# A fused layer kernel: first means on TensorE, attention units in rising and falling sizes with mask and denominators on TensorE, eight residual slots in the down projection

## The diff under test

Projections: the x columns of the first token block come first, with wk loaded beside the ring into the room of wq; their column sums are 16 matmuls with a matrix of ones on TensorE, where before the mean went through memory. The lists put wq's first block and rows 2 earlier, and the four evictions of a job come after the first four items of the list. Attention: units run in sizes 1, 3, 5, 7, 8, 6, 4, 2 for each head; the mask is added by one more matmul, 128 in all; the reciprocals of the denominators are put on a diagonal by VectorE and spread by one float32 matmul with ones per unit, where they went through memory; blocks 0 and 1 of K and V have two places, blocks 2 to 7 one; a weight load is issued two sums ahead, and sums are spread by another rule. Down: eight residual slots in the room of the h loads where there were four, and four weight slots where there were three.

```diff
-    out = [rows[0] + w[0] + xs[0] + [("T", 0)] + w[1]]
+    out = [xs[0] + w[0] + rows[0] + w[1] + [("T", 0)]]
...
         if j == 0:
-            it = rows[1] + sums(3) + xs[1] + [("T", 1)]
-        elif j == 1:
-            it = w[2] + sums(3)
-        elif j in (2, 3, 4, 6, 8):
+            it = rows[1] + w[2] + xs[1] + [("T", 1)]
+        elif j in (1, 2, 3, 4, 6, 8, 10):
             it = sums(8)
         elif j in (5, 7):
-            it = w[2 + (j - 3) // 2] + sums(4)
+            it = w[3 + (j - 5) // 2] + sums(4)
         elif j == 9:
-            it = w[5] + sums(4)
-        elif j == 10:
-            it = rows[2] + sums(4)
+            it = w[5] + rows[2]
         elif j == 11:
-            it = sums(1) + xs[2] + rows[3]
+            it = xs[2] + rows[3]
...
-SIZES = (8, 1, 7, 2, 6, 3, 5, 4)
-SIZES_B = (5, 4, 6, 3, 7, 2, 8, 1)
-UNITS = [(g, nb - 1) for g in range(4) for nb in (SIZES if g % 2 == 0 else SIZES_B)]
+
+UNITS = [(g, nb - 1) for g in range(4) for nb in (1, 3, 5, 7, 8, 6, 4, 2)]
...
-RING = 40
...
+RING = 60
...
-        first = min(S_END[n] + LEAD, S_END[min(n + 1, NU - 1)])
-        last = S_END[min(n + 1, NU - 1)]
+        last = F_END[min(n + 1, NU - 1)]
+        first = min(F_END[n] + LEAD, last)
         for p in range(total):
             want = first + min(last - first, -(-(last - first) * (p * 5) // (total * 4)))
-            while s < want:
-                yield ("S", s) + flat[s]
+            while f < want:
+                yield ("S", s) + flat[f]
+                f += 1
+                s += 1
+            if p == total - 1:
+                yield ("D", s, n)
                 s += 1
             yield ("T", m, n, p // 4, p % 4)
             m += 1
...
+            if it[0] != "T" and it[:2] != ("W", 0):
...
+        if it[:2] == ("W", 0):
+            return (wqh, wql)[it[2] // 2][:, (it[2] % 2) * 4096:(it[2] % 2 + 1) * 4096].bitcast(F32)
...
+                while ev and x + 1 >= 5 - len(ev):
                     yield ev.pop(0)
...
-                    late.append((ring_done[0] + 6, ("M", it[1])))
+                    if it[1]:
+                        late.append((ring_done[0] + 6, ("M", it[1])))
...
+            if it[:2] == ("W", 0):
+                SY.dma_start(out=rslot(it), in_=d_wk[it[2] * 128:(it[2] + 1) * 128, :]).then_inc(w0_in[it[2]], 16)
+                continue
...
-                VE.wait_ge(mean_in, 16 * (t + 1))
+                if t:
+                    VE.wait_ge(mean_in, 16 * t)
+                elif q == 0:
+                    VE.wait_ge(mean_mm, 1)
+                    VE.tensor_scalar(mbc[:, :], pj[7][:, :], float(1.0 / DM), None, op0=OP.mult)
+                    VE.drain()
...
+        for q in range(4):
+            it = ("X", 0, q)
+            TE.wait_ge(raw_in[ring_no[it] % 4], raw_count(it))
+            for a in range(4):
+                last = TE.matmul(pj[7][:, :], ones[:, :], rslot(it)[:, a * 512:(a + 1) * 512],
+                                 start=(q == 0 and a == 0), stop=(q == 3 and a == 3))
+        last.then_inc(mean_mm, 1)
         for j, job in enumerate(JOBS):
...
+    def place(g, b):
+
+        return b + 2 if b >= 2 else b + 2 * (g % 2)
+
+    def kv_in(sem3, g, b):
+
+        return (sem3[g % 2], g // 2 + 1) if b < 2 else (sem3[2], g + 1)
+
+    def k_load(g, b0, b1):
+        if b0 and g:
+            SY.wait_ge(a_s, S_END[8 * g - 2])
+        elif g >= 2:
+            SY.wait_ge(a_s, S_END[8 * g - 9])
+        p0 = place(g, b0) * 128
...
-            SY.dma_start(out=d_rd[n, :].rearrange("(h p) -> p h", p=128),
-                         in_=rden[:, (n % 2) * 8 + 4:(n % 2) * 8 + 8],
-                         allow_slow_non_contiguous=True).then_inc(den_out, 16)
-            SY.wait_ge(den_out, 16 * (n + 1))
-            if n >= 2:
-                SY.wait_ge(o_f, n - 1)
-            SY.dma_start(out=dbc[:, (n % 2) * 512:(n % 2 + 1) * 512],
-                         in_=d_rd[n, :].partition_broadcast(128)).then_inc(den_in[n % 2], 16)
-            if n >= 1:
-                o_store(n - 1)
-            if n + 3 < NU and n >= 1:
+        k_load(0, 0, 2)
+        SY.dma_start(out=of[:, :], in_=d_mask).then_inc(cst_in, 16)
+        q_load(1)
+        k_load(0, 2, 8)
+        v_load(0, 0, 2)
+        q_load(2)
+        q_load(3)
+        v_load(0, 2, 8)
+        k_load(1, 0, 2)
+        v_load(1, 0, 2)
+        for n in range(1, NU + 1):
+            g = n // 8
+            if n + 3 < NU:
                 q_load(n + 3)
-            if n % 8 == 0 and n >= 8 and g < 3:
-                kv_load(g + 1)
-        o_store(NU - 1)
+            if n % 8 == 6 and g < 3:
+                k_load(g + 1, 2, 8)
+            o_store(n - 1)
+            if n % 8 == 7 and g < 3:
+                v_load(g + 1, 2, 8)
+            if n % 8 == 1 and 1 <= g < 3:
+                k_load(g + 1, 0, 2)
+                v_load(g + 1, 0, 2)
...
+            if h == 0 and b in (0, 2):
+                done, count = kv_in(k_in, g, b)
+                TE.wait_ge(done, 16 * count)
...
+            if b < i:
+                TE.matmul(out, ql, kh, start=False, stop=True).then_inc(a_s, 1)
+            else:
+                TE.matmul(out, ql, kh, start=False, stop=False)
+                TE.matmul(bank[:, :], idb[:, :], mask[:, :], start=False, stop=True).then_inc(a_s, 1)
+
+        def denominators(s, n):
+            TE.wait_ge(a_den, n + 1)
+            TE.wait_ge(a_ev, s - 2)
+            TE.matmul(s_ps[s % 3][:, :], ones[:, :], diag[:, :], start=True, stop=True).then_inc(a_s, 1)
...
+            VE.tensor_scalar(dst, s_ps[s % 3][:, :], 1.0, NEG, op0=OP.mult, op1=OP.max,
+                             accum_out=cmx[:, mc:mc + 1]).then_inc(a_ev, 1)
             if b == i:
-                VE.tensor_tensor(dst, s_ps[s % 3][:, :], mask[:, :], op=OP.add).then_inc(a_ev, 1)
-                VE.wait_ge(a_ev, s + 1)
-                VE.tensor_scalar(dst, dst, 1.0, NEG, op0=OP.mult, op1=OP.max, accum_out=cmx[:, mc:mc + 1])
                 VE.drain()
                 m0 = mc - i
                 VE.tensor_reduce(nbias[:, (n % 2) * 4 + h:(n % 2) * 4 + h + 1], cmx[:, m0:m0 + i + 1], axis=AX,
                                  op=OP.max, negate=True).then_inc(a_bias, 1)
-            else:
-                VE.tensor_scalar(dst, s_ps[s % 3][:, :], 1.0, NEG, op0=OP.mult, op1=OP.max,
-                                 accum_out=cmx[:, mc:mc + 1]).then_inc(a_ev, 1)
+
+        def spread(s, n):
+            VE.wait_ge(a_s, s + 1)
+            VE.tensor_copy(dbc[:, :], s_ps[s % 3][:, :]).then_inc(a_ev, 1)
...
-                VE.wait_ge(den_out, 16 * (n - 1))
             if np_ == 2:
                 VE.tensor_tensor(rden[:, c:c + 4], den[:, c:c + 4], den[:, c + 4:c + 8], op=OP.add)
                 VE.drain()
-                VE.reciprocal(rden[:, c + 4:c + 8], rden[:, c:c + 4]).then_inc(a_den, 1)
+                VE.reciprocal(rden[:, c + 4:c + 8], rden[:, c:c + 4])
             else:
-                VE.reciprocal(rden[:, c + 4:c + 8], den[:, c:c + 4]).then_inc(a_den, 1)
+                VE.reciprocal(rden[:, c + 4:c + 8], den[:, c:c + 4])
+            VE.drain()
+            for h in range(4):
+                last = VE.tensor_scalar(diag[:, h * 128:(h + 1) * 128], id32[:, :], rden[:, c + 4 + h:c + 5 + h], None,
+                                        op0=OP.mult)
+            last.then_inc(a_den, 1)
...
             VE.wait_ge(a_pv, t_end(n))
-            VE.wait_ge(den_in[n % 2], 16 * (n // 2 + 1))
-            if n >= 2:
-                VE.wait_ge(o_lo, n - 1)
-            VE.tensor_tensor(of[:, (n % 2) * 512:(n % 2 + 1) * 512], o_ps[n % 2][:, :],
-                             dbc[:, (n % 2) * 512:(n % 2 + 1) * 512], op=OP.mult).then_inc(o_f, 1)
-
+            VE.wait_ge(a_ev, D_AT[n] + 1)
+            if n >= 1:
+                VE.wait_ge(o_lo, n)
+            else:
+                VE.wait_ge(mask_set, 2)
+            VE.tensor_tensor(of[:, :], o_ps[n % 2][:, :], dbc[:, :], op=OP.mult).then_inc(o_f, 1)
+
+        VE.tensor_copy(idb[:, :], id16[:, :]).then_inc(mask_set, 1)
         VE.wait_ge(cst_in, 48)
+        VE.tensor_copy(mask[:, :], of[:, :]).then_inc(mask_set, 1)
...
             sl = abw[:, (a % 2) * 2048:(a % 2 + 1) * 2048]
             SE.wait_ge(ab_in[a % 2], 16 * (a // 2 + 1))
             SE.activation(sl, sl, AF.Abs, accum_out=wacc[:, 128 + a:129 + a]).then_inc(abs_done, 1)
-            if a >= 1 and a + 1 < 64:
-                abs_load(a + 1)
+            if a + 2 < 64:
+                abs_load(a + 2)
...
-            if m % 8 == 5 and n_ab[0] < 64:
+            elif 8 * n_ab[0] <= m and n_ab[0] < 64:
                 abs_sum()
...
-    draw = sb(dctx, "draw", 3 * 2048, F32)
+    draw = sb(dctx, "draw", 4 * 2048, F32)
     dq = sb(dctx, "dq", 3 * 2048, F16)
-    xd = sb(dctx, "xd", 4 * 512, F32)
+    xd = hraw
...
-            if r >= 4:
-                SY.wait_ge(out_st[r % 4], 16 * (r // 4))
-            SY.dma_start(out=xd[:, (r % 4) * 512:(r % 4 + 1) * 512],
```

(118 more changed lines are left out.)

52 lines of the change are left out of this document (16 added, 36 removed).

## The computation

```python
x = x + attention(layernorm(x), wq, wk, wv, wo)     # 16 heads of 128, 4 K/V heads, causal softmax
x = x + ffn(layernorm(x), w_gate, w_up, w_down)     # inner width 8192

def _quant_weight(w):
    scale = jnp.mean(jnp.abs(w)) + EPS
    return jnp.clip(jnp.round(w / scale), -1.0, 1.0), scale
def _quant_act(x):
    s = jnp.max(jnp.abs(x), axis=-1, keepdims=True) / 127.0 + EPS
    return jnp.clip(jnp.round(x / s), -128.0, 127.0), s
def _qlinear(x, w):
    (wq, ws), (xq, xs) = _quant_weight(w), _quant_act(x)
    return jnp.einsum('bsi,oi->bso', xq, wq) * xs * ws
# ffn(x) = _qlinear(silu(_qlinear(x, w_gate)) * _qlinear(x, w_up), w_down)
```

## The kernel as it stood

| What | Value |
|---|---|
| median of 3 runs | 4306.14 us |
| the profiled execution's own time | 4319.98 us |
| its span on the slowest core (core 3); the fastest core | 4318.1 us; 4121.4 us |
| busy: PE, PEld, DVE, ACT, POOL | 85%, 41%, 52%, 44%, 7% |
| mean granted TensorE clock of that core | 0.941 |
| attention transposes, L662, 128x128 float32 | x2304, mean 284 ns |
| first product's wait for GpSimd's low half of x, L527 | 66.2 us, once |
| PE idle in 3925 to 4318 us (down), 393 less 344.70 busy | 48.3 us |
| chain that ended last | PE 54%, DMA 24%, DVE 9%, issue 5%, ACT 4% |

### One profiled run, no edit

How to read it: one execution, slowest core, us unless ns; L and a number is a source line. 1 busy time by engine, 2 the same in 40 slices (tenths; PEclk the granted TensorE clock), 3 DMA queues, 4 the chain that set the end, 5 groups by cost and what they waited for, 6 DMA issues and landing times.

```text
span 4318.1 us, 52566 instructions; the slowest of 8 cores (4121.4 to 4318.1 us)
## 1 busy us (share of the span) xinstructions
PE 3673.6 (85%) x17674; PEld 1788.9 (41%) x17674; DVE 2228.0 (52%) x3468; ACT 1890.7 (44%) x2100; POOL 323.2 (7%) x164
## 2 busy tenths in 40 slices
PE   3799897988968888877888859987999999578998
PEld 1344343433434445544454424433444444233443
DVE  5201142333047676655676643126888888575333
ACT  2433322333446666545565431016777777341000
POOL 2300132333100000000000000000000000000000
PEclk9899998999989999989999879998999999799999
DMA  7866698888754664563445165425666666397444
GB/s 220 224 212 195 197 221 182 232 219 220 245 141 74 89 113 81 100 103 71 65 82 90 18 201 81 68 49 200 218 221 212 222 214 221 124 330 243 162 150 145
DMA packets 226212, 697.00 MB, mean 161 GB/s; under 512 B 75424, under 2 KB 124704, under 8 KB 159904
## 3 DMA queue, kind: packets, MB, share of 16 engines
q1 hardware_dynamic: 216736, 626.53, 51.2%
q10 hardware_dynamic: 9216, 67.11, 8.5%
HBM read 609.58 MB, written 83.99 MB: 161 GB/s over the span
## 4 chain that ended last, share of the span: by engine, by line
PE 54%; DMA 24%; DVE 9%; issue 5%; ACT 4%; POOL 2%; SPq 1%; another core or an unknown queue 1%; DVEq 0%; ACTq 0%; POOLq 0%
PE gyz L1219 10%; PE gxw L1219 8%; PE dps L1403 5%; DMA abw<-wd 5%; DMA st<-stat 4%; PE t_ps L662 3%; PE pj L527 3%; PE pj L528 3%; PE pj L529 3%; DMA out<-xd 2%; DMA hraw<-h_sp 2%; PE oj L980 2%; PE oj L981 2%; PE oj L982 2%; DMA raw<-x_rows 2%
## 5 line engine op out<-in xcount | busy, mean ns | idle before, releaser
L1403 PE MATMUL dps<-dq,hq 128*128 128x512 f16 x2048 | 467.8, 391 | 100.2 <-DVE dq L1366 73.2
L774 ACT CAST ptb<-t_ps 128x512 bf16<-128x512 f32 (+1 forms) x576 | 306.9, 550 | 474.1 <-PE t_ps L662 392.0
L721 DVE TENSOR_TENSOR ptb<-t_ps,ptb 128x512 bf16<-128x512 f32 (+1 forms) x576 | 360.5, 643 | 258.2 <-ACT ptb L774 251.8
L662 PE MATMUL t_ps<-id_s,sring 128*128 128x128 f32 x2304 | 365.4, 284 | 25.1 <-ACT sring L785 25.1
L662 PEld LDWEIGHTS t_ps<-id_s,sring 128*128 128x128 f32 x2304 | 303.1, 148 | 145.6 <-issue 46.5
L714 DVE TENSOR_SCALAR_CACHE_REDUCE sring<-s_ps 128x512 f32<-128x512 f32 x448 | 292.4, 688 | 125.7 <-PE s_ps L652 96.8
L1403 PEld LDWEIGHTS dps<-dq,hq 128*128 128x128 f16 x2048 | 203.2, 100 | 364.7 <-issue 141.2
L680 PE MATMUL o_ps<-ptb,vt 128*128 128x512 bf16 (+1 forms) x576 | 217.5, 378 | 152.0 <-DVE ptb L721 147.1
L480 ACT ACTIVATE raw<-raw 128x2048 f32<-128x2048 f32 x128 | 244.1, 1907 | 178.9 <-DMA raw<-wu 129.5
L785 ACT ACTIVATE sring<-sring,nbias 128x2048 f32<-128x2048 f32 (+3 forms) x192 | 302.6, 1576 | 6.8 <-DVE nbias L711 6.7
L650 PE MATMUL s_ps<-kt,qt 128*128 128x512 bf16 x576 | 224.0, 389 | 69.0 <-DVE sring L714 39.3
(11 more groups left out here) (140 smaller groups left out, 6256.8 us busy)
## 6 DMA issues: line engine op xcount, KB each, us to landing
raw<-wg SPq DMA_DIRECT2D x64, 1024.0 KB, 11.4
raw<-wu SPq DMA_DIRECT2D x64, 1024.0 KB, 12.1
abw<-wd ACTq DMA_DIRECT2D x64, 1024.0 KB, 12.2
fraw<-wg SPq DMA_DIRECT2D x64, 1024.0 KB, 4.9
fraw<-wu SPq DMA_DIRECT2D x64, 1024.0 KB, 8.6
draw<-wd SPq DMA_DIRECT2D x64, 1024.0 KB, 7.0
raw<-x_rows SPq DMA_DIRECT2D x32, 1024.0 KB, 12.1
raw<-x_cols SPq DMA_DIRECT2D x32, 1024.0 KB, 14.9
```

Of the source, the lines that this page charges most:

```text
L662: last = TE.transpose(t_ps[m % 3][:, h * 128:(h + 1) * 128], src, id32[:, :])
L721: VE.tensor_tensor(ptb[:, pc + 512:pc + 1024].rearrange("p (h q) -> p h q", h=4)[:, :, r:], t_ps[m % 3][:, :].rearrange("p (h q) -> p h q" ...
L774: SE.copy(ptb[:, pc:pc + 512].rearrange("p (h q) -> p h q", h=4)[:, :, r:], t_ps[m % 3][:, :].rearrange("p (h q) -> p h q", h=4)[:, :, r:] ...
L1403: last = TE.matmul(dps[i][:, :], hq[:, f * NTOK + i * 128:f * NTOK + (i + 1) * 128], dq[:, (n % 3) * 2048 + b * 512:(n % 3) * 2048 + (b + ...
```

## Expected

TensorE was taken to set the pace while waiting; the change removes waits, not arithmetic. Projections 35 + attention 95 + down 65 = 195 us off 4306, about 4115 us, range 4040 to 4210.

## Measured

New time over old: 0.9476, so faster.

The changed kernel takes 4072.19 us (median of 4 runs, 4063.27 to 4086.76). The ratio to the kernel before is 0.9476, with a 95% interval of 0.9416 to 0.9537: 5.2% faster. The forecast was 4115 us with a range of 4040 to 4210, so the time fell inside it, but the parts did not come out as forecast.

A forecast was written before the change was run, and what follows sets the result against it.

The forecast's parts named there:

- its three parts: Whole kernel: projections 35 us off, attention 95 us off, down 65 us off; together 195 us off 4306.
- a round trip at the end of the stage: Attention's end: the vanished denominator transfer (15.53 us and its return), with the short first unit, gives some 40 us.
- forecast 35 us off: Projections: first product about 30 us sooner with means from TensorE, partly lost again; with earlier evictions and row loads, 35 us off.
- lost again at the second token block: Projections: the second token block's loads come no sooner, so part of the roughly 30 us earlier start is lost.
- forecast 95 us off: Attention: net gain of 95 us from less idle, clock and ends, after the added TensorE matmuls.
- 85 of 196 us: Attention's middle: even score/turn mixing, loads two ahead and no VectorE mask additions remove about 85 us of TensorE's 196 idle.
- 30 by the clock: Attention's middle: the granted clock, 0.94 before, gives back 30 us.
- 40 at the ends: Attention's ends: the short first unit and the vanished denominator transfer give some 40 us.
- 58 us of new TensorE work: Attention: 128 mask matmuls add 28 us; 32 float32 denominator matmuls, at most 1.1 us each, add 30 us.
- forecast 65 us off: Down: eight slots end TensorE's 48 us idle, with some clock, and shorten the tail by 14 us: 65 us off.
- The forecast's tail of 23 us: Down's end: 23 us after the last matmul (4217.65 + 77.01 us), to be shortened by 14 us.
- The danger named for the slower side: Attention: denominator step delays VectorE's low halves, single K/V slots stall groups; loses 80 us, 4360 us; slower by over 1%: 0.02.

## Review

### Why the time was right and two of its three parts were not

**The outcome and its main cause.** The change takes the kernel from 4306 to 4072 us (medians; ratio 0.9476). Of 241 us between the slowest cores, 162 are in attention, 18 in the step behind it, 65 in the down product with its tail, 7 in the stages between; 11 were lost ahead of attention. The main cause is that the softmax denominators no longer go through memory, as 32 stores of 512 single numbers and 32 fetches. The kernel before with that part alone changed is 3.5% faster (ratio 0.9651, 0.9521 to 0.9781). The changed kernel with that part alone undone takes 4337 us, where kernels with other small parts undone take 4101 to 4128 us on the same chip. The second cause is the mask's move from VectorE to TensorE, 66 us in attention when it alone is undone (1179 against 1113 us). The third is the order of the units, 45 us undone alone (1158 us), 32 us if the old rule of the weight sums stands in both kernels. The load two sums ahead is worth nothing (1111 us undone).

One ladder through the profiled executions: attention takes 1275 us before; 1204 with the denominators on TensorE alone; 1144 with the mask there too, order and sums old; 1113 with all. That is 71 + 60 + 31 = 162 us. The kernels ran at different times and on different chips, so a step is good to some 10 us, and the first is worth less trust than that: the kernel with the memory path varies, from 4291 to 4445 us over the four times it was run, and from core to core, while the changed kernel and the ones with only its sums or its evictions undone stayed between 4063 and 4128. In the new order that path costs more, some 236 us against some 155 in the old one (on different chips). There the scaling of an output waited eight times for the fetched values, where in the old order it waited once, at the very end; that the short units, which follow each other, are the reason is argued and not shown.

**What the memory path did, read on a core that it spared.** The forecast counted this path only as a round trip at the end of the stage. On core 3 of the kernel before, ScalarE waited 70.3 us in 13 pieces for a releaser that the trace doesn't know ("remote"). On core 0 of the same execution no such wait stands, and attention took 1158 us there (stretch, its length, busy time of each engine with the number of its instructions, granted clock, DMA share, GB/s):

```profile
core 0: us, PE busy (x) PEld busy (x) DVE busy (x) ACT busy (x) POOL busy (x), PEclk, DMA share, GB/s
1167.40:2325.80 1158.40, 1018.27 (x5760) 604.50 (x5760) 844.79 (x2063) 735.60 (x1120) 34.76 (x31) 0.97 0.40 92
```

The kernel and VectorE's work (845 us) are the same, the stage is 117 us shorter. With the denominators on TensorE alone, on another chip, all eight cores took 1198 to 1212 us: no core stood still, but VectorE was busy 892 us. By this comparison, across two chips, the new way costs some 40 us of the stage, and pays because it ends standstills and waits for late loads, which cost six of the eight cores 105 to 130 us. Moving the mask, 79 us less for VectorE, gives back more than this cost. On core 0 attention went from 1158 to 1112 us, a gain of 46 us and not 162.

With the same small transfers added to the changed kernel and nothing waiting for them, attention took 1223 us on the slowest core, the weight loads 11.4 us instead of 4.9, and the unknown releaser was back. Two cores of that execution were spared as well: on one the weight loads took 11.8 us and attention still only 1130 us. Late landing is a sign of such transfers there and not the cost of them.

**Projections: forecast 35 us off, measured none.** The first product did start sooner, at 48.56 instead of 66.25 us, 18 us and not 30: the means were ready, but the last low half of wk was what ended the wait. The forecast said that part of the gain would be lost again at the second token block; all of it was. The change had moved only the first block's mean to TensorE. The mean of the second still went through memory, and the chain that ended last shows it, before:

```profile
106.93 24.26 DMA st<-stat
131.32 7.74 DMA mbc<-st
```

and after:

```profile
111.05 19.67 DMA st<-stat
130.86 11.11 DMA mbc<-st
```

The statistics need the rows of that block, the last of which is the twentieth load of 1 MB in both kernels, so the store begins no sooner and the mean is back at 139 us before and at 142 us after. GpSimd's low halves of x, which the products need, follow in one row up to 166 and 166.8 us. The idle time of TensorE at that block, before:

```profile
162.78 0.59 PE L527 MATMUL pj<-xh,wkh 128*128 128x512 bf16 x1 [11.68 <-DVE evf L442]
...
182.20 0.59 PE L527 MATMUL pj<-xh,wkh 128*128 128x512 bf16 x1 [1.49 <-DVE evf L442]
```

and after:

```profile
155.57 0.58 PE L543 MATMUL pj<-xh,wkh 128*128 128x512 bf16 x1 [21.39 <-DVE evf L445]
...
168.91 0.59 PE L543 MATMUL pj<-xh,wkh 128*128 128x512 bf16 x1 [11.90 <-DVE evf L445]
...
181.50 0.59 PE L543 MATMUL pj<-xh,wkh 128*128 128x512 bf16 x1 [8.29 <-DVE evf L445]
```

The bracket holds the idle time ahead of the product. The block begins 7 us sooner, then waits 11.9 and 8.3 us more within itself, and at its last quarter, 181.50 against 182.20 us, both kernels stand level. Earlier evictions gave about 6 us at most (1218.8 against 1225.4 us for the last product). The failed step is the 35 us: the forecast named the mean's way through memory as the cause of the late start, took it away for the first block alone, and counted the earlier start nearly in full, although the second block waits for the same round trip.

**Attention: forecast 95 us off, measured 162, and 18 behind it.** The forecast removed 85 of 196 us of TensorE's idle time in the middle, gave 30 by the clock and 40 at the ends, and charged 58 us of new TensorE work. The ends came out: some 17 us less idle time in the first and last stretches of the stage, and 18 behind it. The charge was right in kind, though its own price of 1.1 us makes 35 us for the 32 float32 matmuls and not 30; with the denominators alone moved they were busy 32.7 us. The clock, from 0.94 to 0.99, paid for about all of it and not for 30 us: TensorE is busy 1055 us before and after. The step that failed is the size of the idle time removed in the middle. Of 196 us there (1300 to 2400 us) 50 are left (1311 to 2250 us of the changed kernel), 145 less instead of 85. The forecast laid the 85 on even mixing, loads two ahead and the missing mask additions, and did not see that the denominators' way made the engines stand still.

The waits of the kernel before could have hinted at it. ScalarE's 47.8 us for weights were read as loads issued too late, but the loads were slow: with the denominators off memory and the old rule kept, 5.8 us were left. The Trainium skill, page "DMA: Bandwidth & Descriptors", section "Issuing engines are not separate DMA queues", says that transfers started by ScalarE and SyncE interleave on the same 16 engines. The trace agrees: taking away SyncE's small transfers alone brought ScalarE's loads from 11.7 to 5.0 us.

**Down: forecast 65 us off, measured 51 + 14 = 65.** With eight residual slots the evictions no longer wait for a store and a reload; TensorE's idle in the stage falls from 529 - 467 = 62 to 481 - 454 = 27 us, the clock goes from 0.94 to 0.98, and the tail from 18 to 4 us. (The forecast's tail of 23 us began at a row of the chain; the last product came later, at 4300.3 us. The 14 us held.) The product took 515 to 540 us on every core of the kernel before and of the one with only the denominators moved, 479 to 484 us on every core of the changed kernel, so the gain does not come from attention. No run undid this part alone; that it is the slots and not the fourth weight slot is argued from the chain, which showed seven or eight stores in a row at each border of a group before and shows none now.

**The sum came near partly by luck.** The forecast took 35 us too much in the projections and some 85 too little in and behind attention; only down and the ends of attention stand on the mechanism that was named. On core 0, where nothing stood still before, attention gained 46 us, less than half of the 95 forecast.

**The danger named for the slower side** was that the denominator step on VectorE and the single places of K and V hold TensorE up. The places do not: no wait of TensorE for K or V loads over 1.1 us stands in attention after the change. The denominator step does cost, the 40 us above, and the mask's move hides it; the copy of the spread denominators itself waits 13.2 us for TensorE in nine cases.

### What to carry to other kernels

A transfer of single numbers can be dear not by its own time but by what happens to the engines while it is under way. Loads that land late and a high DMA share beside the bytes (0.48 for 83 GB/s, 0.30 for 88) tell where to look; the price is read from the waits, and from a core of the same execution that has none of them. A few hundred numbers that have to change from one per partition to one per column can go through a diagonal and a matmul with ones. An earlier start of a stage pays only if what the next block waits for comes sooner too, here its mean, which was back at 142 us instead of 139. And where a chain of short steps between engines sets the pace, a step taken off the middle engine counts almost fully (79 us of VectorE, 66 us of the stage), and a step put on it costs almost as much (47 us, some 40), even if TensorE is the busiest.

### What the hardware showed that was not expected

While the small stores and fetches were under way, engines stood still although what they waited for was done. In the kernel before, around 2114 us (timeline; the bracket is the idle time ahead and its releaser):

```profile
2114.11 0.60 PE L662 MATMUL t_ps<-id_s,sring 128*128 128x128 f32 x4
...
2114.76 0.32 SPq L611 DMA_DIRECT2D dbc<-rd_sp  x1
...
2115.84 0.60 PE L662 MATMUL t_ps<-id_s,sring 128*128 128x128 f32 x4
2119.18 0.69 SPq L626 DMA_DIRECT2D o_sp<-ob  x1
2120.17 0.22 SPq L579 DMA_DIRECT2D qt<-q_sp  x1
2120.57 1.07 ACT L774 CAST ptb<-t_ps 128x512 bf16<-128x512 f32 x2 [6.35 <-remote]
2120.81 0.69 DVE L714 TENSOR_SCALAR_CACHE_REDUCE sring<-s_ps 128x512 f32<-128x512 f32 x1 [6.51 <-remote]
```

The transposes were done by 2114.7 us; the cast that needs them began at 2120.57, VectorE's next step at 2120.81, and TensorE had nothing to do from 2116.4 on. ScalarE has 13 such gaps on this core, 70.3 us in all. All twelve over 2 us end within 21 us of the issue of a store of single numbers, eleven of them 15 to 21 us after it. They don't appear on cores 0 and 1 of the same execution (core 0 was 197 us shorter), nor, over 1 us each, after the change or in the kernel before with the denominators alone moved; they came back, 28.4 us on ScalarE and 22.8 on VectorE, on core 6 with transfers on which nothing depended, and in smaller amounts on every core but 2 and 3. It looks as if the signals between engines were held up with the transfers, but no run looked at a signal itself. Why some cores are spared stays open; in both executions they were two neighbours.

The 32 float32 matmuls of 512 columns stand in the record as 64 instructions of 592 ns, and the 16 for the means as 32 in 16.10 us, so 1.0 us each in a dense row: within the 1.1 us that four transposes of 284 ns make.
